# The first stage of a transformer pair: maxima turned instead of probabilities, scores a second time from row strips, and queries and slot logits as three rounded products

**Profile.** How to read it: one execution, slowest core, us unless ns; L and a number is a source line. 1 busy time by engine, 2 the same in 40 slices (tenths; PEclk the granted TensorE clock), 3 DMA queues, 4 the chain that set the end, 5 groups by cost and what they waited for, 6 DMA issues and landing times.

```text
span 1021.1 us, 23246 instructions
## 1 busy us (share of the span) xinstructions
PE 952.4 (93%) x6579; PEld 816.2 (80%) x6579; DVE 769.5 (75%) x2336; ACT 576.2 (56%) x1344; POOL 399.6 (39%) x571
## 2 busy tenths in 40 slices
PE   5999999999999878999999999997999996999995
PEld 4666666666666567999999999986888886999995
DVE  3777777777765336788888888889778878888884
ACT  1688888888887623444443444443555632666663
POOL 1011111111111002544543454454666651777776
PEclk9999999999999999999999999999999998999998
DMA  7765755754740250110010011000123445778785
GB/s 218 180 144 133 168 129 125 167 137 117 171 106 1 85 154 28 38 45 27 27 53 27 27 44 36 27 7 3 51 69 126 156 137 184 125 127 128 126 134 69
DMA packets 91812, 98.42 MB, mean 96 GB/s; under 512 B 14992, under 2 KB 85472, under 8 KB 91744
## 3 DMA queue, kind: packets, MB, share of 16 engines
q1 hardware_dynamic: 77504, 79.11, 29.3%
q0 software_dynamic: 13680, 17.84, 10.4%
q10 hardware_dynamic: 560, 0.66, 0.2%
HBM read 30.18 MB, written 59.01 MB: 87 GB/s over the span
## 4 chain that ended last, share of the span: by engine, by line
PE 54%; DVE 6%; issue 1%; ACT 1%; POOL 1%; another core or an unknown queue 1%; DMA 0%; POOLq 0%; DVEq 0%; ACTq 0%
PE c_out L1374 3%; PE c_turned L1385 3%; PE c_mlp L1378 3%; PE c_hidden L1378 3%; PE c_hidden L1380 3%; PE c_hidden L1379 3%; PE c_cross L1374 3%; PE c_mlp L1379 3%; PE c_mlp L1380 3%; PE m_gate L2220 3%; PE m_gate L2222 2%; PE m_gate L2221 2%; PE c_scores L1374 2%; PE c_turned L1374 1%; PE m_router L2138 1%
## 5 line engine op out<-in xcount | busy, mean ns | idle before, releaser
L1721 POOL DMA_INDIRECT out<-early_weights,aim x71 | 110.6, 1557 | 57.0 <-DMA out<-early_weights,aim 25.3
L1190 ACT ACTIVATE f_hidden<-c_hidden,f_b 128x256 f32<-128x256 f32 x128 | 53.7, 471 | 66.4 <-PE c_hidden L1380 66.4
L1378 PE MATMUL c_mlp<-f_w_hi,f_hidden_hi 128*128 128x256 f32 x256 | 80.7, 315 | 7.6 <-DVE f_hidden_lo L1308 7.5
L1696 POOL DMA_INDIRECT sorted_rows<-m_z,slot_i x64 | 70.0, 1093 | 39.8 <-DVE slot_i L1923 21.0
L1378 PE MATMUL c_hidden<-y2T_hi,f_w_hi 128*128 128x256 f32 x256 | 77.5, 303 | 0.0
L1380 PE MATMUL c_hidden<-y2T_hi,f_w_lo 128*128 128x256 f32 x256 | 72.7, 284 | 0.0
L1379 PE MATMUL c_hidden<-y2T_lo,f_w_hi 128*128 128x256 f32 x256 | 72.6, 283 | 0.0
L1380 PE MATMUL c_mlp<-f_w_hi,f_hidden_lo 128*128 128x256 f32 x256 | 72.4, 283 | 0.0
L1379 PE MATMUL c_mlp<-f_w_lo,f_hidden_hi 128*128 128x256 f32 x256 | 72.4, 283 | 0.0
L784 PE MATMUL ps_probT<-ident,prob 128*77 128x128 f32 x512 | 67.1, 274 | 3.7 <-ACT prob L511 3.2
L628 DVE TENSOR_REDUCE mx<-ps_scores 128x8 f32<-128x616 f32 x64 | 50.9, 795 | 25.4 <-PE ps_scores L714 25.3
(11 more groups left out here) (359 smaller groups left out, 3132.0 us busy)
## 6 DMA issues: line engine op xcount, KB each, us to landing
sorted_rows<-no_row SPq DMA_DIRECT2D x15, 2340.0 KB, 12.1
m_z<-sorted_rows SPq DMA_DIRECT2D x71, 130.0 KB
early_weights<-expert_chunks SPq DMA_DIRECT2D x8, 640.0 KB, 6.1
combT<-combineT_all SPq DMA_DIRECT2D x16, 256.0 KB, 2.3
slT<-slots_all SPq DMA_DIRECT2D x16, 256.0 KB, 2.5
out<-x_all SPq DMA_DIRECT2D x8, 512.0 KB
x_all<-x SPq DMA_DIRECT2D x15, 256.0 KB, 11.4
f_w_stage<-L_xattn_w SPq DMA_DIRECT2D x4, 512.0 KB, 3.5
```

Of the source, the lines that this page charges most:

```text
L1190: last = act.activation(hf[:, q % 2, j, :], psH[:, q % 2, j, :], ACT.Relu, bias=fb1[:, c_:c_ + 1])
L1378: pe.matmul(out, lh, rh, start=start, stop=False, skip_group_check=shared)
L1696: pool.indirect_dma_start(out=sorted_rows[:, :], in_=zn[:, b % 3, t, :], in_offset=None, out_offset=bass.IndirectOffsetOnAxis(ap=slot_i[:, ...
L1721: pool.indirect_dma_start(out=self.out[:, :], in_=xo[:, i % XO, :], in_offset=None, compute_op=ALU.add, out_offset=bass.IndirectOffsetOnAx ...
```

**Starting point.**

| | before |
|---|---|
| time, median of 3 runs | 1020.54 us (1020.53 to 1021.12) |
| span of the profiled execution | 1021.1 us |
| its own time | 1021.12 us |
| TensorE busy over the span | 952.4 us, 93% |
| VectorE, ScalarE, GpSimd busy | 769.5, 576.2, 399.6 us |
| turned probabilities, transposes (x512, TensorE) | 67.1 us |
| turned probabilities, copies (x64, ScalarE) | 64.4 us, 1007 ns each |
| subtraction of the maxima (x64, VectorE) | 51.1 us, 799 ns each |
| maxima (x64, VectorE) | 50.9 us, 795 ns each |
| exponentials (x64, ScalarE) | 52.1 us, 814 ns each |

**Reference program.**

```python
# first attention: 16 heads of 16 columns, all of them against one key and one value head
qp = (q @ Wq + bq).reshape(B, H, S, hd)
kp = k @ Wk + bk
vp = v @ Wv + bv
att = jnp.einsum('bhsd,btd->bhst', qp, kp) * scale
att = jax.nn.softmax(att, axis=-1)
out = jnp.einsum('bhst,btd->bhsd', att, vp)
...
# first mixture: soft slots
logits = jnp.einsum('bnd,des->bnes', x_unit * scale, mu_unit)
dispatch = jax.nn.softmax(logits, axis=1)
combine = jax.nn.softmax(logits.reshape(B, N, E * S), axis=-1).reshape(B, N, E, S)
slot_in = jnp.einsum('bnd,bnes->besd', xn, dispatch)
...
# the model
x = x + jnp.tanh(g_xattn[0]) * _L0_xattn_ref(_layernorm(x, axis=-1), ctx_1024, ctx_1024, ...)
x = x + jnp.tanh(g_ffn[0]) * _L0_ffn_ref(_layernorm(x, axis=-1), ...)
x = x + jnp.tanh(g_xattn[1]) * _L1_xattn_ref(_layernorm(x, axis=-1), ctx_1024, ...)
x = x + jnp.tanh(g_ffn[1]) * _L1_ffn_ref(_layernorm(x, axis=-1), ...)
```

**Patch.**

- The scores are formed twice. The first time, from queries and keys rounded to f32r, they serve the maxima alone; `row_max` writes minus the maximum of each token and head into `mx`.
- `mx` is turned (four transposes a batch) instead of the probabilities. The second scores come out turned, 77 keys on partitions: four row strips of 32 partitions of `kstrip` and `qT` in full precision, and then, into the same bank, the turned maxima through a selecting matrix (f32r). The exponential reads PSUM and writes `probT` itself. The subtraction, `prob` and the copies of turned probabilities are gone.
- Queries and slot logits are three rounded products each (high by high, high by low, low by high) instead of one in full precision; VectorE makes the low parts.
- `order` is another list, and the buffers in PSUM are divided in another way: `ps_scores` has four banks, `ps_probT` is gone, and `psB` is the bank of the turned logits.

```diff
-        kblock = sb("kblock", [P, UG // 2, L])
+        kblock = sb("kblock_rounded", [P, UG // 2, L], F32R)
+        kstrip = sb("k_of_group_in_strip", [P, 2, L])
...
+        zh, zl = sb("zT_hi", [P, KD, S], F32R), sb("zT_lo", [P, KD, S], F32R)
         qT = sb("qT", [P, KD, S])
-        mx = sb("mx", [P, UG])
-        prob = sb("prob", [P, 2, UG, L])
-        probT = sb("probT", [L, G, G, G])
+        qr = sb("qT_rounded", [P, KD, S], F32R)
+        mx = sb("minus_max", [P, TT, KD, UG, HD])
+        mxT = sb("minus_maxT", [P, KD, S], F32R)
+        probT = sb("probT", [L, G, S])
...
-        psS = self.ps(c, "ps_scores", [P, 2, 512])
-        psT = self.ps(c, "ps_probT", [P, UG, P])
-        psB = psT[:, UG // 2:UG, :].rearrange("p g q -> p (g q)")
+        psS = self.ps(c, "ps_scores", [P, 4, 512])
...
+        psB = psM[:].rearrange("p k s -> p (k s)")
...
-        order = [(MID, "scores", 0), (MID, "row_max", 0), (MIX, "xuT_out"), (OUT, "values_out", 0), (MID, "scores_out", 0),
-                 (OUT, "values", 0), (PRE, "ln1_stats"), (OUT, "probT_act", 3), (MIX, "turn_xu"), (OUT, "turn_p", 3),
-                 (PRE, "ln1_mean"), (MID, "exps", 0), (MID, "row_max", 1), (MID, "scores_out", 1), (MID, "scores", 1),
-                 (PRE, "ln1_apply"), (MIX, "logits"), (MIX, "neg_max"), (MIX, "logits_out"), (OUT, "values_out", 1),
-                 (MIX, "combine"), (OUT, "values", 1), (MIX, "neg_maxT"), (MIX, "dispatch"), (MIX, "turn_logits"),
-                 (OUT, "out_rec", 0), (OUT, "out_scale", 0), (OUT, "out_rec", 1), (OUT, "turn_values", 0), (MID, "exps", 1),
-                 (MIX, "normalise"), (OUT, "out_scale", 1), (MIX, "combineT_out"), (MIX, "disp_scale"),
-                 (MID, "probT_act", 0), (MID, "row_max", 2), (PRE, "kv_move"), (MID, "scores_out", 2),
-                 (OUT, "turn_values", 1), (MIX, "turn_comb"), (PRE, "zT_out"), (MID, "scores", 2), (PRE, "rstd1"),
-                 (MID, "turn_p", 0), (OUT, "x1"), (PRE, "kv"), (MIX, "turn_disp"), (OUT, "ln2_stats"), (MID, "row_max", 3),
-                 (OUT, "rstd2"), (MIX, "disp_out"), (OUT, "ln2_mean"), (MID, "scores", 3), (PRE, "turn_z"),
-                 (MID, "exps", 2), (MID, "probT_act", 1), (PRE, "q_out"), (MID, "v_load"), (MID, "turn_p", 1),
-                 (PRE, "queries"), (MIX, "slots_out"), (MID, "exps", 3), (MID, "probT_act", 2), (OUT, "runit"),
-                 (MIX, "slot_inputs"), (MID, "scores_out", 3), (OUT, "ln2_center"), (OUT, "squares"), (PRE, "kv_out"),
-                 (MIX, "comb_scale"), (OUT, "ln2_scale"), (MID, "turn_p", 2)]
+        order = [(MID, "zT_lo"), (PRE, "ln1_stats"), (MIX, "squares"), (PRE, "ln1_mean"), (MID, "scores", 1),
+                 (MIX, "xuT_lo"), (MID, "kv_out"), (MIX, "xuT_out"), (MIX, "neg_max"), (OUT, "exps", 1, 0),
+                 (MID, "row_max", 0), (MIX, "neg_maxT"), (MIX, "turn_logits"), (OUT, "exps", 1, 1), (MIX, "runit"),
+                 (MID, "row_max", 1), (MID, "q_out"), (PRE, "rstd1"), (MID, "q_round"), (OUT, "values", 1),
+                 (MIX, "logits_out"), (MID, "scores", 2), (OUT, "rstd2"), (MIX, "turn_comb"), (MID, "v_load"),
+                 (MID, "scores", 3), (MID, "row_max", 2), (OUT, "values_out", 0), (PRE, "kv"), (MIX, "normalise"),
+                 (MIX, "combine"), (MID, "turn_max"), (MIX, "dispatch"), (OUT, "turn_values", 0), (OUT, "turn_values", 1),
+                 (MID, "row_max", 3), (PRE, "ln1_apply"), (MIX, "turn_disp"), (MID, "turned_scores", 0),
+                 (OUT, "values_out", 1), (MIX, "combineT_out"), (MIX, "disp_scale"), (PRE, "turn_z"), (PRE, "kv_move"),
+                 (MID, "max_out"), (MIX, "disp_out"), (MIX, "slot_inputs"), (OUT, "out_rec", 0), (MID, "turned_scores", 1),
+                 (OUT, "out_scale", 0), (OUT, "out_rec", 1), (OUT, "out_scale", 1), (OUT, "x1"), (OUT, "turn_xu"),
+                 (OUT, "ln2_stats"), (OUT, "ln2_mean"), (OUT, "ln2_center"), (MID, "exps", 0, 0), (MID, "exps", 0, 1),
+                 (PRE, "queries"), (PRE, "zT_out"), (OUT, "logits"), (OUT, "ln2_scale"), (MID, "values", 0),
+                 (MIX, "slots_out"), (MIX, "comb_scale"), (PRE, "scores", 0)]
...
-        def probT_part(eng, copy, b, u):
-            need(eng, pt_mm, b, u + 1)
-            tile, g0 = u // 2, (u % 2) * UG
-            if u % 2 == 0:
-                reuse(eng, pv_mm, b, tile + 1)
-            dst = probT[:, tile * UG:(tile + 1) * UG, :, g0:g0 + UG].rearrange("k h t g -> k (h t) g")
-            copy(dst, psT[0:L].rearrange("k g q -> k q g")).then_inc(pt_ev.sem, 1)
-
...
+            def q_round(b):
+                need(pool, q_ev, b)
+                reuse(pool, sc_mm, b)
+                alone(pool)
+                pool.tensor_copy(qr[:], qT[:]).then_inc(qr_ev.sem, 1)
...
+            def max_out(b):
+                need(act, mt_mm, b)
+                reuse(act, ts_mm, b)
+                act.copy(mxT[:].rearrange("p k s -> p (k s)"), psR[:]).then_inc(mt_ev.sem, 1)
...
-
-            def probT_act(b, u):
-                probT_part(act, act.copy, b, u)
+                act.copy(turned[:, w].rearrange("p (i t g) -> p i t g", i=2, g=G),
+                         (psB, psA[:])[w].rearrange("p (i g t) -> p i t g", i=2, g=G)).then_inc(vt_ev.sem, 1)
...
-            def exps(b, u):
-                need(act, sub_done, b, u + 1)
-                act.activation(prob[:, u % 2], prob[:, u % 2], ACT.Exp, scale=float(D) ** -0.5,
-                               bias=exp_bias[:, 0:1]).then_inc(exp_done.sem, 1)
+            by_bank = probT[:].rearrange("l (k h s w) n -> l h w s k n", k=KD, h=2, s=2)
+
+            def exps(b, w, h):
+                need(act, ts_mm, b, w + 1)
+                if w == 0 and h == 0:
+                    reuse(act, pv_mm, b)
+                act.activation(by_bank[:, h, w], psS[0:L, 2 * h:2 * h + 2, :].rearrange("l s (k n) -> l s k n", k=KD), ACT.Exp,
+                               scale=float(D) ** -0.5, bias=exp_bias[0:L, 0:1]).then_inc(exp_done.sem, 1)
 
...
+            dve.tensor_reduce(pmask[:], gmask[:].rearrange("p (j w) -> p w j", w=2), AX.X, ALU.add)
+            dve.tensor_reduce(maxrow[:], ident[:].rearrange("p (s w c) -> p w c s", s=4, w=2)[:, :, 0, :], AX.X, ALU.add)\
+               .then_inc(masks_step.sem, 1)
+            dve.wait_ge(masks_step.sem, 1)
+            dve.tensor_copy(pick_max[:], spread(maxrow[:].rearrange("p (w a) -> p w a", a=1), 2, L)).then_inc(masks_step.sem, 1)
...
+            dve.tensor_tensor(wql[:], wq, wqh[:].bitcast(F32), ALU.subtract).then_inc(wql_done.sem, 1)
...
+                reuse(dve, ts_mm, b)
+                dve.scalar_tensor_tensor(out=kstrip[:], in0=spread(kT[:].rearrange("p (a l) -> p a l", a=1), 1, 2),
+                                         scalar=bk[:, 0:1], in1=spread(pmask[:].rearrange("p (w a) -> p w a", a=1), 2, L),
+                                         op0=ALU.add, op1=ALU.mult)
...
-            score_groups = psS[:, :, 0:UG // 2 * L].rearrange("p c (g l) -> p c g l", l=L)
+            def zT_lo(b):
+                need(dve, zt_ev, b)
+                dve.tensor_tensor(zl[:].rearrange("p k s -> p (k s)"), psA[:], zh[:].bitcast(F32).rearrange("p k s -> p (k s)"),
+                                  ALU.subtract).then_inc(zl_ev.sem, 1)
 
             def row_max(b, u):
+                tile, chunk, pair = u // 2, u % 2, u % 2
                 need(dve, sc_mm, b, u + 1)
-                dve.tensor_reduce(mx[:].rearrange("p (c g) -> p c g", c=2), score_groups, AX.X, ALU.max)\
+                if u == 0:
+                    reuse(dve, mt_mm, b)
+                groups = psS[:, 2 * pair:2 * pair + 2, 0:UG // 2 * L].rearrange("p c (g l) -> p c g l", l=L)
+                dve.tensor_reduce(mx[:, tile, chunk, :, 0].rearrange("p (c g) -> p c g", c=2), groups, AX.X, ALU.max, negate=True)\
                    .then_inc(mx_done.sem, 1)
 
-            def scores_out(b, u):
-                need(dve, mx_done, b, u + 1)
-                if u < 2:
-                    reuse(dve, pt_mm, b, 3 + u)
-                else:
-                    need(dve, pt_mm, b, u - 1)
-                dve.tensor_tensor(prob[:, u % 2].rearrange("p (c g) l -> p c g l", c=2), score_groups,
-                                  spread(mx[:].rearrange("p (c g a) -> p c g a", c=2, a=1), 3, L),
-                                  ALU.subtract).then_inc(sub_done.sem, 1)
-
-            def probT_out(b, u):
-                probT_part(dve, dve.tensor_copy, b, u)
+            def xuT_lo(b):
+                need(dve, xut_ev, b)
+                dve.tensor_tensor(xul[:].rearrange("p k s -> p (k s)"), psR[:], xuh[:].bitcast(F32).rearrange("p k s -> p (k s)"),
+                                  ALU.subtract).then_inc(xul_ev.sem, 1)
...
+            def mm3(out, lh, ll, rh, rl, start, stop):
+                mm(out, lh, rh, start, False)
+                mm(out, lh, rl, False, False)
+                return mm(out, ll, rh, False, stop)
...
             def queries(b):
```

(130 more changed lines are left out.)

33 lines of the change are left out of this document (17 added, 16 removed).

**Forecast.** TensorE's work was taken to set the first stage's 19.27 us turn; a net 2.5 us less, 2.2 expected after waits, over some 16 turns gave 36 us, hence 985 us, range 964 to 1010.

**Outcome.** The edit saved 2.4% of the run time.

The kernel after takes 996.05 us (995.12 to 996.85, 4 runs) beside 1020.53 us (1019.04 to 1021.12, 4 runs): a ratio of 0.9759, with a 95% interval of 0.9746 to 0.9773. It is 24.5 us faster.

The account below looks back on a forecast made before the run.

Parts of the forecast that it names:

- TensorE sets the turn of the kernel before: Middle of first stage: TensorE busy 24.40 of 25 us, VectorE 18.42, ScalarE 19.43, so TensorE's work sets the 19.27 us turn.
- What leaves and enters TensorE: TensorE, per turn: 3.8, 1.3 to 1.9 and 0.8 us leave; 0.5 and 3.2 come; net about 2.5 less.
- The number of turns: First stage: some 16 turns, each expected 2.2 us shorter, give 36 us, hence 985 us.
- The ring through the four shared banks: First stage, shared score banks: products, maxima, turning and exponentials form a ring of about 14 us; waits take part of the gain.
- The way to slower, row strips that don't overlap: Turned scores: about 4 us a group instead of 1.6; with waits, turn 1.5 us longer, about 1045 us; slower 0.12.
- one pass instead of two: First score products, rounded: estimated 0.25 to 0.4 us each instead of 0.72, together 1.3 to 1.9 us less.

**Why the prediction was right, and which term was mis-sized.**

The main cause of the 24.5 us is that the first score products, which after the change serve the row maxima alone, are rounded: one instruction instead of two for each row half, 0.34 us from start to start instead of 0.72. With these products alone back in full precision the changed kernel took 1013.44 us, 17.4 us more; with these products alone rounded, the kernel before took 1004.19 us instead of 1019.35.

The forecast was 985 us, 964 to 1010; the kernel took 996.05, which is 24.5 us saved where 36 were forecast. A turn, below, is the time in which the pipeline of the first stage handles one batch; the start of a batch's key product marks its place.

- **TensorE sets the turn of the kernel before: right.** With ScalarE's and VectorE's subtraction, exponentials and copies halved and TensorE's work left alone, the turn stayed at 19.27 us and the time at 0.9996 (0.9986 to 1.0005) of before; with the first scores rounded and nothing else, the turn fell to 18.17 us.
- **What leaves and enters TensorE: right in sum, off in three pieces, and the sum in part by luck.** The forecast was 2.5 us a turn, with 2.2 after waits; the turn fell from 19.27 to 16.92 us in the middle. The turned scores, the second set of scores that the exponential reads, cost 1.26 and about 1.3 us instead of 1.6 each; rounding the four first score products gave 1.2 us of the turn instead of 1.3 to 1.9; queries and logits, forecast at 0.8, save 0.6 us of TensorE and nothing of the turn, because with these two products back in full precision the turn is 16.95 us as well: what the rounded form gains inside the changed kernel, 0.4 us, became waits. On the other side the exchange of turned probabilities for turned maxima, with the new order, took 1.15 us off the turn, where the forecast's terms for it (3.8 us leave, 0.5 and 3.2 come) leave 0.1. So two misses of about 0.8 and 1 us cancelled.
- **The number of turns: mis-sized; this is the term that missed.** "Some 16 turns" of 2.2 us each, which is 35.2 and was put at 36, counted every batch as a middle one. Twelve turns lie between the 4th and the last batch's keys; they gave 28.2 us. The first three turns became 2.0 us longer and the part behind the last keys 2.9, which the forecast left out. The first part would be 2.5 us shorter instead of longer without the added dummy products, whose result nothing uses: with 14 of them instead of 48 in the first turn, the 4th batch's keys came at 56.98 us instead of 61.44 (59.45 in the kernel before), and the kernel took 991.27 us.
- **The ring through the four shared banks: the wrong ring.** The forecast set part of the gain aside for waits on a ring of about 14 us, in which products, maxima and exponentials share four banks; it did not say what the 14 us are made of. From 61 to 265 us TensorE of the changed kernel waits 2.4 us in all for the normalised rows, 2.0 for the low part of the queries' input, 2.0 for the rounded queries, and never for an exponential. What holds this stretch of the shortened turn runs from the normalised rows through ScalarE's queue (squares, copy, two exponentials, queries) to GpSimd's rounding and the next score product, 5.20 us, the same whether the query and logit products take 3.13 or 3.55 us in it.
- **The way to slower, row strips that don't overlap: it did not come.** The forecast's slow case had four row strips one behind the other, about 4 us for a group of turned scores. Eight full-precision instructions of 512 columns and four rounded ones take 1.26 us. The eight instructions of the slot products, 256 columns each, take 1.72 us from start to start in the kernel before and 1.88 after; from that, eight of 512 columns one behind the other would take 3.4 to 3.8 us and four rounded ones, at 0.12 us for 256 columns, 1.0 more, an estimate: the strips run about 3.5 to 3.8 times as fast. The Trainium skill, page "TensorE: Matmul & The Clock Gate", section "Measured speedup vs the span model", states 3.07 times for four row strips with 512 columns; the trace here agrees in kind.

The exchange, with the new order, is worth 1.15 us a turn but only 3.2 us in all (1015.90 us with the first scores, queries and logits in full precision, beside 1019.06), because the first turns are 7.6 us longer there. The added dummy products are among these 7.6 us. If they cost there the 4.5 us that they cost in the changed kernel, the exchange without them would be worth some 7 to 8 us, an estimate that no run here tests. What the exchange gives besides is that the probabilities still come from full-precision scores, while the rounded ones serve the maxima alone. The Trainium skill, page "FP8 and Floating Point Precision", section "TensorE Precision Notes", states that a true f32 product makes four passes through the array. Here, a full-precision product of 256 columns over all 128 rows takes 0.43 to 0.47 us (two instructions) and a rounded one 0.12, which fits. The first score products, in two halves of 64 rows, went only from 0.72 to 0.34 us, a factor of 2.1; the forecast's "one pass instead of two" is right for their instructions and near the measured time, and no trace here shows passes.

**What to carry to other kernels.**

Where TensorE fills the turn, look first for products whose result only steers, such as a maximum: they can be rounded. Here that was the type of two tiles, worth 17.4 us in the changed kernel, where the rebuilding around it brought 3.2 as it was built. Without the rebuilding the same rounding, worth 15.2 us, reaches the probabilities too. Count the gain over the turns in the middle, and price the first and last turns by themselves, dummy products included (4.5 us here). When an engine that fills the turn becomes faster, look for the chain that takes over: here it ran through the order of steps on ScalarE, and a faster query product disappeared in it.

**What was not expected of the hardware.**

At the end of the first stage the kernel after has a stretch with a granted clock of 0.91; the windows of 300 to 320 us in after, and of 295 to 315 us, nearly the same stretch, in that kernel with 14 dummy products instead of 48 in its first turn:

```profile
300.00:320.00 20.00, 14.19 (x85) 12.22 (x87) 6.09 (x16) 8.18 (x25) 2.15 (x4) 0.91 0.00 1
```

```profile
295.00:315.00 20.00, 13.67 (x93) 11.46 (x94) 6.47 (x17) 9.39 (x26) 2.15 (x4) 1.00 0.02 3
```

In that stretch of after, the last batch's rounded products follow each other every 0.21 us instead of 0.12 (timeline of TensorE of after):

```profile
306.42 0.55 PE L751 MATMUL ps_logits<-mu_unit_hi,xuT_hi 128*128 128x256 f32 x1 [1.08 <-ACT xuT_hi L550]
306.76 0.41 PE L751 MATMUL ps_logits<-mu_unit_lo,xuT_hi 128*128 128x256 f32 x1
306.98 0.41 PE L751 MATMUL ps_logits<-mu_unit_hi,xuT_lo 128*128 128x256 f32 x1
```

That goes with the lower of the clock's two levels, 1.2 GHz instead of 2.4. Ahead of it TensorE waited 1.44 us for the normalised rows, did one group of transposes and two dummies, and waited 1.08 us more. The other kernel went through the same waits (1.43 and 1.08 us) at full clock, so these waits alone do not decide it. The kernel after with the first scores in full precision had the waits (1.43 and 1.08 us) and the lower clock, 0.91 from 318 to 338 us; the two kernels with queries and logits in full precision waited 1.44 and then only 0.31 us there, and stayed at 1.00. Twelve products at 0.21 instead of 0.12 us are about 1.1 us, most of the 1.2 us by which the kernels with 48 and with 14 dummy products differ between the last batch's keys and the next stage (54.83 and 53.59 us). What tips the clock there stays open.
